# One f32 product in place of three bf16 terms for the node sums of end tiles

**Trace summary.** One profiled execution on the slowest core, in us unless ns is written; L12 is line 12 of the kernel. 1 busy time (PEld: TensorE's weight loads), 2 busy tenths in 40 slices (PEclk: granted clock), 3 DMA queues, 4 the chain that ended last, 5 costly groups with the idle time before them and its releaser, 6 DMA issues.

```text
span 1889.8 us, 45373 instructions
## 1 busy us (share of the span) xinstructions
PE 1696.4 (90%) x16778; PEld 1473.8 (78%) x16778; DVE 1432.7 (76%) x5514; ACT 1036.5 (55%) x2014; POOL 1025.1 (54%) x1075
## 2 busy tenths in 40 slices
PE   1606898999999989999999759999999999999998
PEld 1503677888877756777777549999999999999998
DVE  7969998999998335666663458888777777787776
ACT  1715575666667350000000257877777777777776
POOL 3364105655650004556652057777777777777775
PEclk9956999999999999999999889999999999999999
DMA  3005535455463646666666133443444444444442
GB/s 99 1 1 170 210 136 195 162 206 211 160 229 128 254 174 222 227 247 250 246 235 226 55 82 105 104 111 103 120 120 104 111 111 105 111 105 123 115 104 72
DMA packets 135014, 276.48 MB, mean 146 GB/s; under 512 B 21160, under 2 KB 82393, under 8 KB 134794
## 3 DMA queue, kind: packets, MB, share of 16 engines
q1 hardware_dynamic: 98427, 201.82, 31.1%
q0 software_dynamic: 34784, 71.17, 14.5%
q10 hardware_dynamic: 1584, 0.59, 0.1%
HBM read 192.26 MB, written 84.45 MB: 146 GB/s over the span
## 4 chain that ended last, share of the span: by engine, by line
PE 45%; DVE 19%; POOL 16%; issue 14%; DMA 5%; ACT 1%; DVEq 1%; SPq 0%; POOLq 0%
PE ps L1108 23%; POOL cells L809 9%; PE ps L1278 6%; DVE hot L1589 4%; PE ps L1271 4%; PE ps L1289 4%; POOL cell_hi L809 3%; PE ps L1094 2%; POOL cell_lo L809 2%; PE ps L1141 2%; DMA cell_hi<-b_rows,work 2%; DVE hot L1583 2%; DVE keys L1613 1%; DMA cells<-b_rows,work 1%; DVE slab L1464 1%
## 5 line engine op out<-in xcount | busy, mean ns | idle before, releaser
L1108 PE MATMUL ps<-slab,table 128*128 128x320 bf16 x4704 | 689.8, 301 | 2.5 <-DVE table L1827 2.4
L1108 PEld LDWEIGHTS ps<-slab,table 128*128 128x128 bf16 x4704 | 461.3, 98 | 169.0 <-DVE table L1827 2.9
L899 ACT ACTIVATE slab<-ps 128x980 bf16<-128x980 f32 x256 | 322.4, 1274 | 191.8 <-PE ps L1094 191.7
L809 POOL DMA_INDIRECT cells<-b_rows,work x336 | 320.7, 954 | 102.2 <-issue 97.2
L1278 PE MATMUL ps<-slab 125*128 125x128 bf16 x5496 | 357.0, 219 | 0.1
L1278 PEld LDWEIGHTS ps<-slab 125*128 125x128 bf16 x5496 | 333.3, 98 | 4.3 <-DVE slab L1908 0.2
L1271 PE MATMUL ps<-table 125*128 125x128 f32 x1800 | 316.6, 285 | 1.7 <-DVE table L1902 1.7
L1002 ACT ACTIVATE lnw<-iota_w,keys 128x125 f32<-128x125 f32 x900 | 289.8, 389 | 1.6 <-POOL slab L800 1.6
L1271 PEld LDWEIGHTS ps<-table 125*128 125x128 f32 x1800 | 249.4, 192 | 1.9 <-issue 1.9
L1016 ACT ACTIVATE slab<-ps 128x384 f32<-128x384 f32 x300 | 145.9, 486 | 172.1 <-DVE ps L1917 171.0
L769 POOL DMA_INDIRECT hot<-t_rows,pairs x160 | 167.2, 1045 | 128.6 <-PE ps L1141 85.6
(11 more groups left out here) (304 smaller groups left out, 2154.2 us busy)
## 6 DMA issues: line engine op xcount, KB each, us to landing
slabs_d<-slab SPq DMA_DIRECT2D x16, 3920.0 KB, 12.6
slab<-slabs_d SPq DMA_DIRECT2D x16, 3920.0 KB, 14.3
hot<-lane_d SPq DMA_DIRECT2D x50, 576.0 KB
t_rows<-table SPq DMA_DIRECT2D x2, 4800.0 KB, 17.7
cells<-b_rows,work POOLq DMA_INDIRECT x336
inv<-inv_row SPq DMA_DIRECT2D x32, 160.0 KB, 10.5
keys<-up_d SPq DMA_DIRECT2D x50, 96.0 KB
keys<-down_d SPq DMA_DIRECT2D x50, 96.0 KB
```

Source lines behind the costliest of these rows:

```text
L809: p.indirect_dma_start(rows_g[gi % RS][:, j, :], None, b_rows, bass.IndirectOffsetOnAxis(ap=node_t[:, t:t + 1], axis=0)).then_inc(e_gath[g ...
L899: a.activation(slab[par][:, :, u * UB * BW:(u + 1) * UB * BW].rearrange("p h (k d) -> p k h d", k=UB), psum_unit(u).rearrange("p k (h d) - ...
L1108: last = t.matmul(ps[:, 4 + par, 0:width], table[:, k // TERMS, k % TERMS, :], slab[par][:, k // TERMS, 0:width], start=k == 0, stop=k == ...
```

**Starting point.**

- time, median of 3 runs: 1889.53 us (1885.81 to 1890.92)
- profiled execution's own time: 1891.6 us
- its span: 1889.8 us
- TensorE products busy: 1696.4 us (90%), 16778 records
- VectorE busy: 1432.7 us (76%)
- ScalarE busy: 1036.5 us (55%)
- GpSimd busy: 1025.1 us (54%)
- mean granted clock of TensorE: 0.96

**Task.**

```python
h = relu(layernorm(x))
x = x + gnn0(h, edges)            # two rounds of mean aggregation over edges
h = relu(layernorm(x))
# the stage that the change touches:
h_edge = concat([h[src], h[dst]])                   # 106250 edges, 6250 nodes, width 128
m_ij = relu(h_edge @ W_interact + b_interact)
m_i = segment_sum(m_ij, src) / 4
x = x + h + relu((h + m_i) @ W_update + b_update)
```

**Modification.**

`bt` holds B once, as f32, in place of three bf16 terms; VectorE writes it directly, and the two subtractions on GpSimd, the copy on ScalarE and their semaphores go. `end_hot` becomes f32, since both operands of the product are f32. The loop over the terms in `edge_sum` becomes one product. What waited for the last term waits for VectorE's write of the last chunk of B.

```diff
--- before.py
+++ after.py
@@ -278,11 +278,10 @@
         tail_inv = [cells[:, 0:ROWS - DENSE], work[:, 0:ROWS - DENSE]]
         assert RT * RB <= 2 * CAP and GD * KT <= 5 * NT and ROWS - DENSE <= min(KW, 2 * CW)
 
-        bt_all = slab[1][:, :, :].rearrange("p h n -> p (h n)")
-        bt = bt_all[:, 0:2 * EB * TERMS * D].rearrange("p (t k f) -> p t k f", k=TERMS, f=D)
-        o = 2 * EB * TERMS * D
-        end_hot = bt_all[:, o:o + 4 * MW * P].rearrange("p (s w e) -> p s w e", s=4, w=MW)
-        assert o + 4 * MW * P <= HI * SC
+        bt = slab_f[1][:, 0:2 * EB * D].rearrange("p (t f) -> p t f", f=D)
+        o = 2 * EB * D
+        end_hot = slab_f[1][:, o:o + 4 * MW * P].rearrange("p (s w e) -> p s w e", s=4, w=MW)
+        assert o + 4 * MW * P <= HI * SC // 2
         msg_f = slab_f[0][:, NT * D:NT * D + 3 * GW]
         assert NT * D + 3 * GW <= HI * SC // 2
         msg = msg_f.rearrange("p (s n) -> p s n", s=3)
@@ -298,7 +297,6 @@
         hist_sum = work[0:TH * HH, 0:HH * TH * HL].rearrange("p (h n) -> p h n", h=HH)
         hist_at = work[:, HH * TH * HL:HH * TH * HL * 3 // 2].bitcast(bf16)
         bslot = cells[:, 0:2 * CW].rearrange("p (s t f) -> p s t f", s=2, t=CT)
-        brest = tslot[:, :, :].rearrange("p s (t f) -> p s t f", f=D)
         src_hot = [x[:, :, :].rearrange("p s n -> p (s n)")[:, k * GT * BN:(k + 1) * GT * BN].rearrange(
             "p (j n) -> p j n", j=GT) for x in (tslot, rest) for k in range(3)]
         l_f = iota_b[:, :].bitcast(f32)
@@ -380,9 +378,6 @@
         f_b = sem("f_b")
         f_aok = sem("f_aok")
         f_bok = sem("f_bok")
-        f_brest = sem("f_brest")
-        f_bmid = sem("f_bmid")
-        f_blo = sem("f_blo")
         f_st = [sem(f"f_st{k}") for k in range(2)]
         f_sta = sem("f_sta")
         s_past = [sem(f"s_past{k}") for k in range(2)]
@@ -788,18 +783,6 @@
                                          ).then_inc(l_rows[L], 16)
             fetch_tail(1)
 
-            for c in range(NC):
-                bk = ends_at.index(c) if c in ends_at else None
-                if bk is not None:
-                    pool.wait_ge(f_bok, c + 1)
-                    to = bt[0:BN, bk * CT:(bk + 1) * CT, :, :]
-                    p.tensor_tensor(out=brest[0:BN, bk % 2, :, :], in0=bslot[0:BN, c % 2, :, :], in1=to[:, :, 0, :],
-                                    op=ALU.subtract).then_inc(f_brest, 1)
-                if bk is not None:
-                    pool.wait_ge(f_bmid, bk + 1)
-                    p.tensor_tensor(out=to[:, :, 2, :], in0=brest[0:BN, bk % 2, :, :], in1=to[:, :, 1, :],
-                                    op=ALU.subtract).then_inc(f_blo, 1)
-
             def fetch(gi):
                 b, g = divmod(gi, GB)
                 if gi >= RS:
@@ -973,13 +956,6 @@
                              ps_f[0:BN, 2048:2048 + CW].rearrange("p (t f) -> p t f", f=D), ACT.Copy
                              ).then_inc(f_aok, 1)
 
-            def b_mid(c):
-                if c in ends_at:
-                    k = ends_at.index(c)
-                    act.wait_ge(f_brest, k + 1)
-                    a.activation(bt[0:BN, k * CT:(k + 1) * CT, 1, :], brest[0:BN, k % 2, :, :], ACT.Copy
-                                 ).then_inc(f_bmid, 1)
-
             for c in range(2):
                 norm_rows(NS_[1], sums(c), c)
             for c in range(NC):
@@ -988,9 +964,6 @@
                     act.wait_ge(f_h3, c + 1)
                     norm_rows(NS_[1], sums(c + 2), c + 2)
                 a_part(c)
-                if c:
-                    b_mid(c - 1)
-            b_mid(NC - 1)
 
             def source_hot(gi):
                 if gi > 5:
@@ -1006,7 +979,7 @@
                 a.activation(src_hot[gi % 6], far, ACT.Relu, scale=-1.0, bias=one_c[:, 0:1]).then_inc(e_srchot, 1)
 
             act.wait_ge(q_lane, 1)
-            act.wait_ge(f_blo, 6)
+            act.wait_ge(f_bok, NC)
             for gi in range(SOON):
                 source_hot(gi)
             for gi in range(NGR):
@@ -1257,7 +1230,7 @@
                     t.matmul(ps[:, 6, 0:BN], g_msg, g_hot, start=True, stop=True).then_inc(g_sum, 1)
 
             pe.wait_ge(f_aok, NC)
-            pe.wait_ge(f_blo, 6)
+            pe.wait_ge(f_bok, NC)
 
             def edge_sum(gi):
                 b, g = divmod(gi, GB)
@@ -1274,9 +1247,8 @@
                         pe.wait_ge(e_endhot, gi + 1)
                         for w in range(w0, w1):
                             at = w if end < SIDE else 2 * EB - 1 - w
-                            for k in range(TERMS):
-                                t.matmul(to, end_hot[0:BN, gi % 4, w - w0, :], bt[0:BN, at, k, :],
-                                         start=False, stop=w == w1 - 1 and k == TERMS - 1)
+                            t.matmul(to, end_hot[0:BN, gi % 4, w - w0, :], bt[0:BN, at, :],
+                                     start=False, stop=w == w1 - 1)
                 last.then_inc(e_sum, 1)
 
             def source_sum(gi):
@@ -1843,14 +1815,12 @@
                 dve.wait_ge(f_b, c + 1)
                 if c > 1:
                     dve.wait_ge(f_st[c % 2], 32 * (c // 2))
-                    older = [k for k in ends_at if k <= c - 2]
-                    dve.wait_ge(f_brest, len(older))
                 made = ps_f[0:BN, 3072:3072 + CW].rearrange("p (t f) -> p t f", f=D)
                 b_i = bias[0:BN, 0:1, :].to_broadcast([BN, CT, D])
                 last = v.tensor_tensor(out=bslot[0:BN, c % 2, :, :], in0=made, in1=b_i, op=ALU.add)
                 if c in ends_at:
                     k = ends_at.index(c)
-                    last = v.tensor_tensor(out=bt[0:BN, k * CT:(k + 1) * CT, 0, :], in0=made, in1=b_i, op=ALU.add)
+                    last = v.tensor_tensor(out=bt[0:BN, k * CT:(k + 1) * CT, :], in0=made, in1=b_i, op=ALU.add)
                 last.then_inc(f_bok, 1)
 
             keep_h3(0)
@@ -1886,7 +1856,7 @@
                     dve.wait_ge(g_added, T * NB + b + 1)
 
             dve.wait_ge(f_aok, NC)
-            dve.wait_ge(f_blo, 6)
+            dve.wait_ge(f_bok, NC)
 
             def prepare(gi):
                 b, g = divmod(gi, GB)
```

**Predicted.** The prediction took TensorE to bound the edge stage. From 1889.5 us it added 117 for window products and took off 3 for the earlier start and 6 for hidden gathers: 1997 us; it predicted 1995 us, range 1972 to 2025.

**Effect.** The kernel now needs 3.8% more time.

The changed kernel takes 1961.55 us (median; 1959.17 to 1963.03) against 1889.38 us for the one before on the same chip: a ratio of 1.0384, with a 95% interval from 1.0373 to 1.0396. It is 72 us slower.

The account below looks back on a forecast made before the run.

Parts of the forecast that it names:

- TensorE alone sets the time of the stage: Edge stage, 1250 to 1350 us: TensorE busy all 100 us, VectorE 80.6, ScalarE 78.6, GpSimd 75.7, so TensorE's product cost sets the time.
- an f32 product costs more than three bf16 ones: Window products on TensorE: 232 ns for one f32 against 168 ns for three bf16, 64 ns more per window, 117 us.
- a slower TensorE hides late gathers: Edge stage: a slower TensorE hides part of the late gathers, a gain of perhaps 6 us.
- the stage would start 3 us earlier without the split of B: Entry to the edge stage: without the split's last subtraction on GpSimd ahead of the first gather, some 3 us earlier.
- VectorE has room for f32 one-hots: Edge stage: writing one-hots as f32 makes VectorE slower, but a fifth of its time is free; no time added.
- the time could end on the other side if an f32 record ran below 84 ns between like ones: Window products: three bf16 would then cost as much, leaving only the shorter entry, about 1885 us; chance of faster 0.04.

**Why the direction was right and the size too large.**

**The main cause.** The kernel is 72 us slower because a window's node sum now takes TensorE one f32 product, which the profile shows as two records of 111.7 ns from start to start, 223.3 ns in all, in place of three bf16 products of 55.8 ns, 167.5 ns, in a stage in which TensorE is busy nearly all the time. That is 55.8 ns more for each of 1832 windows, 102.3 us; 30 us of it came back in other terms. The run that shows it left the kernel before as it was, its bf16 one-hots and its split of B too, and gave each window a fourth bf16 product: 1981.21 us, 1.0464 times the kernel before, hence slower still than the change. The Trainium skill, in "FP8 and Floating Point Precision", section "TensorE Precision Notes", counts true FP32 as four passes through the array; these traces agree, with 223.3 / 55.83 = 4.00.

**Where the rest went.** The profiled spans differ by 72.1 us:

| term | us | from |
|---|---|---|
| window products | +102.3 | 1832 x 55.83 ns |
| changes from bf16 to f32 that are gone | -16.0 | 300 x 53.3 ns |
| earlier start of the stage | -3.0 | 1134.16 to 1131.18 us |
| waits for gathered rows that are gone, and what they brought with them | -11.2 | what is left over |
| sum | +72.1 | spans: 1961.9 - 1889.8 |

The last term is a remainder, so the sum closes by itself. Before, 5496 x 55.83 ns + 3700 x 111.67 ns + 16.0 us are 736.0 us of a stage of 755.6, so 19.6 us are left; after, 7364 x 111.67 ns are 822.3 us of 830.7, so 8.4 are left. Most of the difference is seen directly. TensorE's idle time in the stage fell from 8.0 to 0.4 us. Each of ten waits for late rows also made the products behind it start 0.26 us later than the idle time alone. And the last ten products took 2.50 us before, at a granted clock that fell to 0.50 (the 1.2 GHz level) after TensorE had been idle for 1.84, 0.88 and 0.38 us, against 1.38 us after the change. Together these are 7.6 + 2.6 + 1.1 = 11.3 us.

**Step by step.**

- That TensorE alone sets the time of the stage: it held for the changed kernel, where TensorE is busy for 100 us in each window of 100 us from 1150 to 1850 us. It did not quite hold for the kernel before. The prediction read GpSimd's busy share of 75.7% as room to spare, but GpSimd started a gather of rows of B every 1.25 us, 0.30 us of which the profile doesn't count as busy, and 600 of them need 750 us against TensorE's own 736. So not all of what TensorE's products gained in length went into the time.
- That an f32 product costs more than three bf16 ones: it held. Its price was the step that failed. The prediction took 232 ns, from a pitch (the distance from one record's start to the next) of 116 ns, chosen between the 111 ns of six records and the 128 ns of four; measured were 223.3 ns, two records of 111.7. The four records stood right behind bf16 products, and their extra 0.05 us was a price for the change from bf16 to f32, paid once in a group of three tiles and not by each record. Spread over the windows it gave 117 us where 102.3 were due, 14.7 too many.
- The same 0.05 us, read rightly, was also a gain that the prediction put at nothing: with all products f32 the price isn't paid, 16.0 us less. With the six source products moved between the bf16 window products, two such changes stood in each group and each cost 0.05 us in the timeline, though the total moved by 0.1% only, as waits for gathered rows went away at the same time; with the same move in the kernel with f32 windows the stage lasted 830.6 us against 830.7.
- That a slower TensorE hides late gathers: it held, but the 6 us for it came from no row, and the account gives 11.2. VectorE waited 113.9 us for gathered rows before and not at all after. With half of the gathers left out of the kernel before, the stage was 12.6 us shorter, about what the late rows had cost it.
- That the stage would start 3 us earlier without the split of B: it started 2.98 us earlier in this pair of traces. Single traces scatter: the three kernels with the split and all their gathers started the stage between 1132.50 and 1134.95 us, the four without the split between 1130.56 and 1133.22, which is 2.5 us earlier on average.
- That VectorE has room for f32 one-hots: it held. The mean write went from about 270 to 295 ns and its busy share of 100 us stayed near 80, since there were fewer groups in that time.
- That the time could end on the other side if an f32 record ran below 84 ns between like ones: it didn't, at 111.7 ns.

The three missed sizes add up: 14.7 + 16.0 + 5.2 = 35.9 us, from the forecast sum of 1997 us to 1961 us. The first two, 30.7 us, are one misreading: the price of a change of type was taken for a part of the price of an f32 record.

**Why an f32 product doesn't get below this.** Weight loads and passes run side by side, and each needs about 110 ns a record. With 64 of the 128 moving columns the pitch of the loads stayed at 111.7 ns and the kernel at 1964.85 us; with 64 of the 128 weight columns the records still came at 109 ns, and the kernel went up to 2058.09 us. The Trainium skill, in "TensorE: Matmul & The Clock Gate", section "Weight-path perf modes — Fast Weight Load (FWL) and DoubleRow", has a faster weight load for 128 weights of a type other than FP32. The traces agree so far as bf16 records with a load each come at 55.8 ns and f32 ones don't, even with half of the columns to move.

**What to carry to other kernels.**

Price products on a busy TensorE by passes: here an f32 product of 128 by 128 cost four bf16 ones, so on TensorE it loses against three bf16 terms, and by these prices it would win only against more than four, which no run tried; what the split costs on other engines counts only where it is on the path. Take the pitch from long runs of like records, and keep what a run loses at its start as a term of its own, counted by runs. When the full engine gets slower or faster, ask which waits of the others appear or vanish: a tenth of the price was given back here by gathers that were no longer late. And don't take a busy share for spare time: GpSimd at 76% had none, as the distance from one gather to the next, times their number, was as long as the stage. By the same sum (an estimate) a faster TensorE would have gained this kernel little.

**What the runs showed of the hardware.**

- A run of f32 products behind bf16 ones loses 0.05 us (0.50 us for four records in place of 0.45), 16.0 us over 300 runs. It fits an f32 weight load of 111.7 ns that a product of 56 ns doesn't cover. Behind f32 products with 64 moving columns the four records take 0.50 us as well, but that run had gained as much at its head, and its group kept its 2.90 us.
- A gather by GpSimd took it 0.95 us and held up the next for 0.30 us more, so 1.25 us each, 750 us for 600.
- Products with 64 weight columns between products with 128 cost some 0.3 us a run of them, 93 us over 300 groups: 0.14 us going into the run and 0.19 us coming out. Narrowing an operand to save time did the reverse.
- A kernel can absorb a cost that its timeline plainly shows: 297 more changes of type, some 16 us of TensorE time, moved the total by 0.09%, within its interval. The rise filled time that TensorE had spent waiting for late gathers.
